# Splitting attention 1's query weights in two halves, behind the last expert's combine weights

**Trace summary.** The page is one execution under the profiler, slowest core; times in us unless marked ns, Lnnn a source line. Parts: engine busy times, 40 slices in busy tenths (PEclk is TensorE's granted clock), DMA queues, the critical chain, the costliest instruction groups (busy, mean ns, idle before and its releaser), DMA issues.

```text
span 217.7 us, 3974 instructions; the slowest of 8 cores (209.4 to 217.7 us)
## 1 busy us (share of the span) xinstructions
PE 193.0 (89%) x1398; PEld 177.9 (82%) x1398; DVE 155.2 (71%) x327; ACT 128.5 (59%) x309; POOL 73.7 (34%) x77
## 2 busy tenths in 40 slices
PE   7889899999789789999999999179996979999984
PEld 7779799897579579999999999176495979998973
DVE  1737999746567877799987771494687877864773
ACT  2344643543145949974876770926477998874181
POOL 8591000820002620057333206061465547750000
PEclk9999999999699999999999999958999999999998
DMA  6598997050092002978699999999960000000001
GB/s 147 124 247 170 241 388 307 6 47 2 0 292 96 0 3 66 312 226 200 242 233 275 295 284 228 311 184 189 210 134 0 6 0 0 3 0 0 3 0 48
DMA packets 11348, 30.03 MB, mean 138 GB/s; under 512 B 2370, under 2 KB 8066, under 8 KB 8706
## 3 DMA queue, kind: packets, MB, share of 16 engines
q1 hardware_dynamic: 7874, 25.79, 40.1%
q0 software_dynamic: 2560, 3.15, 12.0%
q10 hardware_dynamic: 896, 0.85, 1.5%
HBM read 25.33 MB, written 0.26 MB: 118 GB/s over the span
## 4 chain that ended last, share of the span: by engine, by line
PE 52%; DVE 21%; DMA 11%; issue 7%; ACT 5%; POOL 1%; ACTq 0%; DVEq 0%
PE bank L475 24%; PE bank L785 8%; DMA ring<-in_w_q 8%; DMA wk<-in_Wk 4%; DVE x L1269 3%; PE bank L597 3%; PE bank L882 2%; DVE prob_lo L407 2%; ACT ex L383 2%; PE bank L496 2%; PE bank L372 2%; PE bank L803 2%; DVE xn L1276 2%; DVE neg_max L398 2%; PE bank L717 2%
## 5 line engine op out<-in xcount | busy, mean ns | idle before, releaser
L785 PE MATMUL bank<-w_s,h_s 128*128 128x256 f32 x192 | 27.3, 303 | 5.9 <-DVE w_s L407 5.7
L785 PEld LDWEIGHTS bank<-w_s,h_s 128*128 128x128 f32 x192 | 25.7, 208 | 6.3 <-issue 6.3
L475 PE MATMUL bank<-slots_sb,ring 128*128 128x128 f32 x256 | 30.0, 275 | 0.0
L475 PEld LDWEIGHTS bank<-slots_sb,ring 128*128 128x128 f32 x256 | 29.3, 192 | 0.0
L419 POOL TENSOR_TENSOR ex<-ex,row_inv 128x512 f32<-128x512 f32 x20 | 21.4, 1068 | 20.9 <-DVE row_inv L404 20.9
L410 POOL TENSOR_TENSOR eo_s<-eo_raw,eo_s 128x256 fp32r<-128x256 f32 x7 | 8.3, 1184 | 46.4 <-ACT eo_s L1113 46.4
L1102 ACT ACTIVATE ex<-bank,b_sb 128x128 f32<-128x128 f32 x64 | 17.8, 385 | 3.6 <-PE bank L475 3.6
L407 DVE TENSOR_TENSOR w_s<-ring,w_s 128x1024 fp32r<-128x1024 f32 x16 | 19.5, 1217 | 0.5 <-ACT w_s L1057 0.5
L1379 DVE CAST h_s<-ex 128x512 fp32r<-128x512 f32 x16 | 8.1, 509 | 14.2 <-ACT ex L1102 14.2
L1057 ACT ACTIVATE w_s<-ring 128x1024 fp32r<-128x1024 f32 x16 | 16.8, 1069 | 2.1 <-PE bank L785 1.9
L383 ACT ACTIVATE ex<-bank,neg_max 128x256 f32<-128x256 f32 x32 | 14.9, 474 | 4.0 <-DVE neg_max L398 3.7
(11 more groups left out here) (231 smaller groups left out, 506.3 us busy)
## 6 DMA issues: line engine op xcount, KB each, us to landing
ring<-in_w SPq DMA_DIRECT2D x16, 1024.0 KB, 10.8
k_both<-k POOLq DMA_DIRECT2D x8, 256.0 KB, 9.2
k_low<-k SPq DMA_DIRECT2D x8, 256.0 KB, 8.4
kv_raw<-in_w_kv SPq DMA_DIRECT2D x2, 768.0 KB, 12.9
slot_raw<-in_slots SPq DMA_DIRECT2D x1, 1024.0 KB, 5.7
b_sb<-in_b POOLq DMA_DIRECT2D x8, 128.0 KB, 8.3
ring<-in_w_q SPq DMA_DIRECT2D x1, 1024.0 KB, 16.8
ring<-in_w_out SPq DMA_DIRECT2D x1, 1024.0 KB, 14.9
```

The source lines that it names most:

```text
L475: last = nc.tensor.matmul(dst, l, r, start=i == 0, stop=i == len(prods) - 1)
L785: last = nc.tensor.matmul(bank(O0 + e % 2)[:, 0:D], l, r, start=hc == 0 and i == 0, stop=hc == HT - 1 and i == 2)
```

**Starting point.**

| what | value |
|---|---|
| median of 3 runs | 219.3 us (219.28 to 219.72) |
| the profiled execution, its own time | 219.81 us |
| its span, slowest core (8 cores: 209.4 to 217.7) | 217.7 us |
| PE, PEld busy | 89%, 82% of the span |
| DVE, ACT, POOL busy | 71%, 59%, 34% |
| chain of waits: DMA ring<-in_w_q | 8.3% of the span |
| DMA ring<-in_w_q, issue to landing on core 6 | 18.0 us |
| DMA k_low<-k x8 of 256 KB, first issue 144.4 us | 8.4 us to landing, median |
| SPq, the eight k_low issues | 13.88 us from 144.37 us (core 6), 14.38 us from 137.07 us (core 2) |
| first scores product on k_both and k_low | 160.34 us |

**Computes.**

```python
x = x + _L0_xattn_ref(_layernorm(x), ctx_768, mask, Wq, Wk, Wv, Wo)      # 16 heads of 16
x = x + _L0_ffn_ref(_layernorm(x), ...)                                   # soft mixture of experts
x = x + _L1_xattn_ref(_layernorm(x), ctx_768, w_q, w_k, w_v, w_out, b)    # 16 heads of 64
x = x + _L1_ffn_ref(_layernorm(x), W_r, W_k, W_v, mu_r, mu_k)

def _L0_ffn_ref(x, ...):          # E = 8 experts, S = 128 slots each, HID = 1024
    ...
    h = jnp.einsum('besd,edh->besh', slots, w1) + b1[None, :, None, :]
    h = jax.nn.gelu(h, approximate=False)
    eo = jnp.einsum('besh,ehd->besd', h, w2) + b2[None, :, None, :]
    out = jnp.einsum('bmd,bnm->bnd', eo.reshape(b, e * s, DIM), combine)
def _L1_xattn_ref(x, cond, w_q, w_k, w_v, w_out, b_out):
    q = (x @ w_q).reshape(B, SQ, N_HEADS, D_HEAD)      # w_q is 256 x 1024
    ...
```

**Change tried.** The split of w_q is done in two halves of 1024 columns per partition (wq0 for the first 128 rows of w_q, wq1 for the other 128). Both high parts are made by ScalarE in loop step 7, behind the combine weights' high part of expert 7 and ahead of expert 7's output split. The low part of wq0 is VectorE's, in step 7 between the combine weights' low part and the sum of expert 7's output with its bias. The low part of wq1 is GpSimd's, behind its issues of the second half of k_both. The split of w_out on ScalarE keeps its place. The first query product now waits for both low parts, under two semaphores.

```diff
--- before.py
+++ after.py
@@ -300,7 +300,7 @@
         cmax_ready, cbc_ready, cshifted, cexp_ready = sem("cmax_ready"), sem("cbc_ready"), sem("cshifted"), sem("cexp_ready")
         csum_ready, cinv_ready, ones_made = sem("csum_ready"), sem("cinv_ready"), sem("ones_made")
         slot_copied = sem("slot_copied")
-        w1_hi, w1_lo = sem("w1_hi"), sem("w1_lo")
+        w1_hi, w1_lo, wq_lo = sem("w1_hi"), sem("w1_lo"), sem("wq_lo")
         h_ready, gelu_done, h_hi_made, h_lo_made = sem("h_ready"), sem("gelu_done"), sem("h_hi_made"), sem("h_lo_made")
         w2_hi, w2_lo, w2_used = sem("w2_hi"), sem("w2_lo"), sem("w2_used")
         eo_last = sem("eo_last")
@@ -338,9 +338,9 @@
 
         def split_of(name):
             raw_qo, raw_f = ring[slot_of(RAW_QO)], ring[slot_of(RAW_F)]
-            if name == "wq":
-                return (raw_qo[:, 0, :], wq1[:, 0, :, :].rearrange("p c n -> p (c n)"),
-                        wq1[:, 1, :, :].rearrange("p c n -> p (c n)"))
+            if name[:2] == "wq":
+                c = int(name[2])
+                return (raw_qo[:, 0, c * A1:(c + 1) * A1], wq1[:, 0, c, :], wq1[:, 1, c, :])
             if name == "wo":
                 return (raw_qo[:, 1, :], wo1[:, 0, :, :].rearrange("p c n -> p (c n)"),
                         wo1[:, 1, :, :].rearrange("p c n -> p (c n)"))
@@ -351,7 +351,7 @@
 
         x3T = [bank(b)[:, 0:N] for b in (G, Y)]
 
-        SPLITS = ["wq", "wo", "wf0", "wf1", "wf2"]
+        SPLITS = ["wq0", "wq1", "wo", "wf0", "wf1", "wf2"]
 
 
         def logit_bank(n):
@@ -831,6 +831,7 @@
                 pe.wait_ge(q1_lo, 2 * (1, 3)[j - 2])
             if j == 0:
                 pe.wait_ge(x2_made, 1)
+                pe.wait_ge(wq_lo, 1)
                 pe.wait_ge(w1_lo, 1)
                 pe.wait_ge(g_lo, lo_of("zT"))
             for i in range(2):
@@ -1036,9 +1037,10 @@
             full, hi, _ = split_of(name)
             if name[:2] == "wf":
                 act.wait_ge(w1_lo, 2)
+                act.wait_ge(wq_lo, 1)
                 act.wait_ge(ring_loaded[slot_of(RAW_F)][0], 16 * uses(RAW_F))
             else:
-                act.wait_ge(ring_loaded[slot_of(RAW_QO)][SPLITS.index(name)], 16 * uses(RAW_QO))
+                act.wait_ge(ring_loaded[slot_of(RAW_QO)]["qo".index(name[1])], 16 * uses(RAW_QO))
             nc.scalar.activation(hi, full, ACT.Copy).then_inc(w1_hi, 1)
 
         def act_slots(act, k):
@@ -1122,12 +1124,12 @@
                 if e + 1 < E:
                     for half in range(2):
                         act_w2_hi(act, e + 1, half)
+                if e == E - 1:
+                    act_split1(act, "wq0")
+                    act_split1(act, "wq1")
                 eo_hi(e)
-                if e == E - 1:
-                    act.wait_ge(eo_part, E)
-                    act_split1(act, "wo")
-                if e == E - 3:
-                    act_split1(act, "wq")
+            act.wait_ge(eo_part, E)
+            act_split1(act, "wo")
 
         def act_heads1(act, p):
             act.wait_ge(pv_done, U_HEAD1 + 2 * p + 2)
@@ -1365,10 +1367,10 @@
                 if j == 1:
                     dve_unit_lo(dve, U_SLOT + 3)
 
-        def dve_split1(dve, name):
-            full, hi, lo = split_of(name)
-            dve.wait_ge(w1_hi, SPLITS.index(name) + 1)
-            dve_lo(lo, full, hi).then_inc(w1_lo, 1)
+        def dve_wq0_lo(dve):
+            full, hi, lo = split_of("wq0")
+            dve.wait_ge(w1_hi, SPLITS.index("wq0") + 1)
+            dve_lo(lo, full, hi).then_inc(wq_lo, 1)
 
         def dve_experts(dve):
             def h_split(e):
@@ -1399,6 +1401,8 @@
                     nc.vector.reciprocal(comb_stat[:, 2, :], bank(Y)[:, 0:2 * NT:2]).then_inc(cinv_ready, 1)
                 if e + 1 < E:
                     w2_lo_of(e + 1, 0)
+                else:
+                    dve_wq0_lo(dve)
                 dve.wait_ge(eo_part, e + 1)
                 dve.wait_ge(b2_loaded[e % 2], 16 * (e // 2 + 1))
                 at_least(dve, eo_lo_made, e - 1)
@@ -1406,8 +1410,6 @@
                                         ALU.add).then_inc(eo_made, 1)
                 if e + 1 < E:
                     w2_lo_of(e + 1, 1)
-                if e == E - 2:
-                    dve_split1(dve, "wq")
                 if e == E - 1:
                     dve.wait_ge(eo_hi_made, E)
                     dve_lo(eo_s[:, e % 2, 1, :], eo_raw[:, e % 2, :], eo_s[:, e % 2, 0, :]).then_inc(eo_last, 1)
@@ -1579,6 +1581,7 @@
 
             pool.wait_ge(w2_lo, 2 * E)
             pool_k_both(pool, 1)
+            pool_split1(pool, "wq1")
             pool.wait_ge(eo_part, E)
             nc.gpsimd.memset(v1_lo[:, :, :, 1, :].bitcast(F32), 0.0).then_inc(v1_lo_zero, 1)
             pool.wait_ge(xn_made, 2)
```

**Effect.** Run time went down by 1.6%.

| | before | changed |
|---|---|---|
| median | 219.37 us (219.28 to 219.72, 4 runs) | 216.05 us (215.44 to 216.44, 4 runs) |
| ratio, 95% interval | | 0.9841 (0.9804 to 0.9878) |
| profiled execution, its time | 219.81 us | 215.71 us |
| its spans | 209.4 to 217.7 us | 210.4 to 213.6 us |

A forecast was written before the change was run, and what follows sets the result against it. The prediction took ScalarE's fixed order, waiting for w_q ahead of expert 7's gelus, as the bound. Span 217.7 - 7.3 - 0.5 + 1 = 210.9 us, plus 1.6 gives 212.5, rounded to 212.3 us; range 210.3 to 215.0.

The forecast's parts named there:

- ScalarE no longer waits for w_q ahead of expert 7's gelus: ScalarE ahead of expert 7's gelus: removing the w_q wait and 1.91 us copy saves 7.3 us of span.
- the forecast's way to a slower kernel: w_q lands still later, ScalarE and VectorE wait, GpSimd's half holds the first query product: 220.5 us; chance of slower 0.03.
- VectorE's half: Ahead of expert 7's output sum: about 1.4 us under the output product instead of 2.82 us; gain up to 1 us.
- GpSimd's half as free work: GpSimd's low part of wq1: about 2.3 us, ready several us ahead of the first query product.
- the core without a stall: Core 2, whose w_q was there in time: span 209.4 against core 6's 217.7 us, clock 1.000 against 0.984.
- The term for the key copies: At attention 1's first scores, some 8 us sooner: 0 to 3 us of new waiting for key copies, most likely 1.
- The addition of 1.6 us from span to time: Whole kernel: the median time stands 1.6 us above the span of before, taking 210.9 us to 212.5 us.

**Why the prediction was right in its direction and wrong in its size.**

**The main cause of the gain: ScalarE no longer waits for w_q ahead of expert 7's gelus.** The prediction had this step, and it held. In the kernel before, seven of the eight cores waited 3.5 to 6.2 us for the load of w_q; in the changed kernel none does. On the slowest core of before the gelus began at 137.91 us, behind 6.21 us of waiting and a copy of 1.91 us; on the slowest core of the changed kernel they began at 130.30 us. The clock that the stall had cost came back too: expert 7's output product took 3.12 instead of 5.13 us (before, its granted clock was 0.50 from 142 to 146 us). ScalarE came to the halves at 136.90 us (forecast: near 137) and found w_q landed, on every core, so the forecast's way to a slower kernel, waits for w_q at the new places, did not come about. VectorE's half took 1.22 us (forecast 1.4, half of a row that had run against one of GpSimd's). At the sum of expert 7's output the kernel was 8.4 us ahead, against 7.8 us forecast (7.3 for wait, copy and clock, and 0.5 for the halved low part). This is read from the two traces; the kernel was not run with this part of the change alone.

**The step that failed: GpSimd's half as free work, since it is ready in time.** The forecast took its length (2.3 us; it took 2.40) and its deadline, the first query product, and it met that deadline. It left out what the instruction does while it runs. It fell on VectorE's low part of expert 7's output (eo_s), on which the last combine product hangs, and that took 2.08 to 2.85 us on the eight cores instead of 0.42. With GpSimd's instruction made to wait for it and nothing else changed, it took 0.42 or 0.43 us again on all eight cores. The kernel then took 213.9 instead of 215.6 us on the same chip (medians of only three and two executions), and the median span of the cores was 210.35 instead of 212.3 us (36 and 40 spans).

The Trainium skill, "SBUF — State Buffer", section "Who interferes with whom", says that a VectorE instruction with both inputs in SBUF contends with a GpSimd instruction that reads SBUF, and that one with at most one SBUF input, outside the two-port modes, does not. The traces agree: eo_s reads eo_raw and eo_s, both in SBUF, and was held. Two rows that read a PSUM bank were not: the sum that makes the next block's input (x_in) took 0.87 us beside GpSimd's 2.37 us for wq1, and the low part of the normed tokens (xT_lo) 0.69 us at 152.54 us beside GpSimd's 4.54 us for w_out from 149.50 us. The same section says that the order of issue decides who blocks. Here VectorE's row begins ahead of GpSimd's on core 2 (139.98 against 140.13 us) and it was still VectorE that was held; the recorded start does not tell who has won.

**What hung on it and was not forecast: the clock.** The forecast took over the clock of the core without a stall, 1.000. The held instruction left TensorE 2.5 us without work ahead of the last combine product; then the granted clock was 0.50 from 144 to 148 us on the slowest core. The combine product took 1.62 instead of 0.95 us and attention 1's value products behind it 6.77 instead of 4.45 us. On that core the sum is 2.1 us of hold, 0.7 us in the combine product and 1.7 us until the first split of attention 1: 4.5 of the 8.4 us won were given back. With 11 products of the identity matrix put in the gap and the hold left as it was, 51 of 54 spans kept a clock of 0.998 or more, against 14 of 72 of the changed kernel, so the gap is what costs the clock. In the median over the cores that is 0.5 to 1.4 us; the chips of the two kernels differ, and no run narrows it.

**The term for the key copies: wrong here, and there once the hold is gone.** The forecast gave back 0 to 3 us, likeliest 1, because the first scores would come ahead of the key copies. The changed kernel has no such wait on any core: the hold and the slow clock delayed the scores to 156.43 us on the slowest core (forecast: about 152), past the copies. With GpSimd's instruction made to wait, so that the hold is gone, the wait is there, 0.4 to 2.2 us on six of eight cores. The two costs overlap, so taking the first away pays 1.7 us and not the 2.1 to 2.4 us of the hold and the clock on top.

**The addition of 1.6 us from span to time** took the span of one execution and the median time of others. In the same execution the difference was 2.1 us, before (219.81 and 217.7) and after (215.71 and 213.6). That is 0.5 us of the 3.75 us by which the forecast of 212.3 us missed 216.05 us. Another 0.2 us is the step from the sum, 212.5 us, to the 212.3 us forecast, 0.3 us is that the median lies above the profiled execution, and 2.7 us are the span itself (213.6 against 210.9 us).

In sum, on the slowest cores: 217.7 - 8.4 + 4.5 = 213.8 us of span, measured 213.6; with 2.1 us it is 215.7, the time of the profiled execution.

The core without the stall was a good model for what the change removes and none for what it adds: that core itself went from 209.4 to 211.0 us.

**What to carry to other kernels.**

Before work goes to GpSimd, look at what VectorE runs in the same microseconds: if it is a short instruction on the path with both operands in SBUF, it may last as long as the long one of GpSimd. Two remedies were measured: put the GpSimd instruction behind it with a wait, or leave the work on VectorE where it lies under a product; here 1.22 us under the last combine product cost nothing. A third, cutting the GpSimd instruction into shorter ones, follows from VectorE getting through between two of them, and was not tried. After a stall is removed, the path meets the next transfers (here the key copies and, on one core, the bias of the last expert), so a gain read from the stall alone can be an upper bound.

**What was not expected of the hardware.**

A VectorE instruction of 0.42 us took up to 2.85 us beside one of GpSimd of 2.4 us, and ended 0.28 to 0.30 us behind it on all eight cores; another of 0.42 us took 0.96 us beside one of 1.19 us and ended 0.29 us behind it (core 0). When GpSimd had two long instructions back to back (4.90 us), VectorE took 2.84 us and got through between them. The GpSimd instruction took 2.37 to 2.40 us with or without the overlap. The same TensorE gap of 2.5 us cost the clock on six cores but not on two: core 2 kept 1.000 and its ten value products took 4.46 us, core 0 was granted 0.50 and they took 6.77 us. Why one core keeps its clock and its neighbour does not was not settled.
